# The reciprocal standard deviation of a layer norm computed on DVE alone, one slot sooner

## The diff under test

`sqrt_pair` on ACT goes. `rstd` no longer starts from ACT's root and a reciprocal: it makes a first guess from the bits of the variance (a shift, then a subtraction from a constant), and takes three Newton steps in place of two. It is called right after `stats`, at the end of the odd slot (and once ahead of the slots), where it was called in the even slot behind the first gate product.

```diff
-            def sqrt_pair(p):
-                A.wait_ge(mud, p + 1)
-                A.activation(pc[:, p % 2, 4:6], pc[:, p % 2, 2:4], Act.Sqrt).then_inc(sqa, 1)
...
-            sqrt_pair(0)
...
-                if t % 2 == 0 and 2 <= t + 2 < NT:
-                    if t >= 0:
-                        sqrt_pair((t + 2) // 2)
                 if t + 2 < NT:
                     center(t + 2)
...
                 y, x, z = q[:, 4:4 + k], q[:, 2:2 + k], q[:, 6:6 + k]
-                V.wait_ge(sqa, p + 1)
-                inc(V.reciprocal(y, y))
-                step()
-                for i in range(2):
+                step()
+                V.wait_ge(mud, p + 1)
+                inc(V.tensor_single_scalar(z.bitcast(I32), x.bitcast(I32), 1, Alu.logical_shift_right))
+                step()
+                inc(V.tensor_scalar(y.bitcast(I32), z.bitcast(I32), -1.0, float(0x5f3759df), Alu.mult, Alu.add))
+                step()
+                for i in range(3):
                     inc(V.tensor_mul(z, y, y))
                     step()
                     inc(V.tensor_mul(z, z, x))
                     step()
                     inc(V.tensor_scalar(z, z, -0.5, 1.5, Alu.mult, Alu.add))
                     step()
-                    if i == 0:
+                    if i < 2:
                         inc(V.tensor_mul(y, y, z))
                         step()
                     else:
                         V.tensor_mul(y, y, z).then_inc(rsd, 1)
...
             stats(0)
+            rstd(0)
...
                 if 0 <= t < NT:
                     glu(2 * t)
-                if t % 2 == 0 and 0 <= t + 2 < NT:
-                    rstd((t + 2) // 2)
...
                 if t % 2 == 1 and t + 3 < NT:
                     stats((t + 3) // 2)
+                    rstd((t + 3) // 2)
```

More of the change, by code:

```diff
@@ L11 @@
 I8 = mybir.dt.int8
+I32 = mybir.dt.int32
 Alu = mybir.AluOpType
@@ L226, in build_nc @@
     mud = sem("mean_ready_dve")
-    sqa = sem("sqrt_act")
     rsd = sem("rstd_dve")
```

## The program it belongs to

```python
xn = layernorm(x)                                   # (x - mean) / sqrt(var + 1e-5), D = 1024
# branch 1: gated depthwise convolution
h = xn @ W1 + b1; a, g = split(h, 2)                # 1024 -> 2048
conv = depthwise_conv(a * sigmoid(g), softmax(csw)) # 15 taps over the tokens
r1 = conv @ W2 + b2
# branch 2: feed-forward part with int8 activations and ternary weights
h = bit_linear(xn, w1)                              # 1024 -> 4096
h = silu(depthwise_conv3(h) + conv_b)
r2 = bit_linear(h, w2)                              # 4096 -> 1024
out = x + r1 + r2
```

## The kernel as it stood

| | |
|---|---|
| time, median of 3 runs | 1669.07 us (1668.96 to 1669.82) |
| the profiled execution: its own time, its span | 1670.93 us, 1669.4 us |
| spans of the 8 cores | 1651.3 to 1669.4 us |
| busy share of the span: PE, DVE, ACT, POOL | 85%, 70%, 55%, 21% |
| window 150 to 230 us: PE, DVE, ACT busy; DMA | 68.7, 54.8, 52.4 of 80 us; 266 GB/s |
| window 230 to 310 us: PE, DVE, ACT busy; DMA | 70.6, 56.9, 47.4 of 80 us; 270 GB/s |
| window 390 to 470 us: PE, DVE, ACT busy; DMA | 72.4, 62.4, 59.5 of 80 us; 248 GB/s |
| highest DMA rate in the page's 40 slices | 286 GB/s |
| chain of waits, 200 to 400 us: share of the loads of `fw2t` | 12.9% |

### Profiler output for the unedited kernel

How to read it: one execution, slowest core, us unless ns; L and a number is a source line. 1 busy time by engine, 2 the same in 40 slices (tenths; PEclk the granted TensorE clock), 3 DMA queues, 4 the chain that set the end, 5 groups by cost and what they waited for, 6 DMA issues and landing times.

```text
span 1669.4 us, 23724 instructions; the slowest of 8 cores (1651.3 to 1669.4 us)
## 1 busy us (share of the span) xinstructions
PE 1424.6 (85%) x7397; PEld 631.3 (38%) x7397; DVE 1167.4 (70%) x1772; ACT 926.0 (55%) x1352; POOL 347.6 (21%) x162
## 2 busy tenths in 40 slices
PE   0768987988899898689989989989989989989978
PEld 0323433444344443234434434434434434433333
DVE  5456776777877558777777777877877876876860
ACT  3356566586686545536546646646646636636621
POOL 0000110210210210141161061061061061061061
PEclk9978989999899889889999999999999999999999
DMA  9987887587786712001021021021021021011011
GB/s 266 194 206 241 286 269 246 197 253 231 236 264 213 224 64 101 26 0 51 1 76 51 1 76 51 1 76 51 1 76 51 1 76 51 1 50 51 1 51 63
DMA packets 79538, 184.75 MB, mean 111 GB/s; under 512 B 14243, under 2 KB 39091, under 8 KB 79414
## 3 DMA queue, kind: packets, MB, share of 16 engines
q1 hardware_dynamic: 42150, 124.60, 24.1%
q10 hardware_dynamic: 37264, 58.64, 11.3%
HBM read 140.35 MB, written 42.86 MB: 110 GB/s over the span
## 4 chain that ended last, share of the span: by engine, by line
PE 37%; DVE 26%; issue 15%; ACT 10%; DMA 8%; ACTq 2%; DVEq 1%; SPq 1%; POOL 0%; POOLq 0%
PE pb L1068 14%; PE pb L1120 13%; DVE h L955 5%; DVE h L849 5%; DVE h L852 4%; PE pb L1018 4%; PE pb L1054 4%; ACT h L552 2%; DVE n2T L964 2%; DMA stg<-fw1t 2%; ACT eo L653 2%; DVE bst L733 2%; DMA stg<-W 2%; DMA stg<-fw2t 2%; DMA scr_T<-wbf 1%
## 5 line engine op out<-in xcount | busy, mean ns | idle before, releaser
L1120 PE MATMUL pb<-q,n2T 128*128 128x512 fp8e4 x2048 | 485.7, 387 | 62.2 <-ACT n2T L637 23.6
L1068 PE MATMUL pb<-nTg,q 128*128 128x512 bf16 x2048 | 474.8, 380 | 35.6 <-DVE h L852 33.1
L1120 PEld LDWEIGHTS pb<-q,n2T 128*128 128x128 bf16 x2048 | 199.9, 99 | 328.7 <-issue 112.3
L849 DVE SCALAR_TENSOR_TENSOR h<-pb,cw,h 128x511 f32<-128x511 f32 x256 | 191.1, 746 | 183.8 <-ACT HL L556 183.0
L1068 PEld LDWEIGHTS pb<-nTg,q 128*128 128x128 fp8e4 x2048 | 195.6, 98 | 292.5 <-issue 78.6
L1018 PE MATMUL pb<-W1b,xnT 128*128 128x512 bf16 x1056 | 268.5, 413 | 0.0
L552 ACT ACTIVATE h<-pb,cb,cw 128x512 f32<-128x512 f32 x256 | 194.2, 770 | 49.8 <-PE pb L1068 49.8
L852 DVE SCALAR_TENSOR_TENSOR h<-pb,cw,h 128x510 f32<-128x510 f32 x256 | 191.5, 748 | 26.6
L408 POOL TENSOR_TENSOR h<-h,s2b 128x1024 f32<-128x1024 f32 x64 | 181.5, 2865 | 123.1 <-ACT s2b L642 123.1
L561 ACT ACTIVATE h<-h 128x1024 f32<-128x1024 f32 x128 | 135.3, 1057 | 118.9 <-DVE h L867 102.5
L389 POOL TENSOR_TENSOR xb<-xb,b2b_c 128x1024 f32<-128x1024 f32 x32 | 79.6, 2507 | 561.4 <-DMA xb<-xin 561.4
(11 more groups left out here) (106 smaller groups left out, 1130.3 us busy)
## 6 DMA issues: line engine op xcount, KB each, us to landing
stg<-fw1t SPq DMA_DIRECT2D x64, 512.0 KB, 6.5
stg<-fw2t SPq DMA_DIRECT2D x64, 512.0 KB, 6.5
xb<-xin ACTq DMA_DIRECT2D x32, 512.0 KB, 6.3
scr_r<-xb ACTq DMA_DIRECT2D x32, 512.0 KB, 3.7
rr<-scr_r SPq DMA_DIRECT2D x32, 512.0 KB, 4.8
out<-eo SPq DMA_DIRECT2D x31, 512.0 KB, 3.2
xr<-xin ACTq DMA_DIRECT2D x29, 512.0 KB, 7.0
scr_n<-nTs ACTq DMA_DIRECT2D x16, 512.0 KB, 6.5
```

Source lines behind the costliest of these rows:

```text
L849: inc(V.scalar_tensor_tensor(s[:, 1:512], bank[:, 0:511], cw[:, c, 1:2], s[:, 1:512], Alu.mult, Alu.add))
L1068: ins = T.matmul(bank[:], q1[:, k, c * 128:(c + 1) * 128], nTg[:, g % 2, k, :], start=(k == 0), stop=(k == KC - 1))
L1120: ins = T.matmul(pb[3 + 2 * i + b][:], n2T[:, hc, tt:tt + 128], q2[:, hc, b * 512:(b + 1) * 512], start=(hc == 0), stop=(hc == HCN - 1))
```

## Expected

The prediction took the even slots' serial chain after the statistics to bound the first stage: waits of 43 us at most could go, about 60% was kept, and 1669 less 26 gave 1643 us, 1624 to 1662 in 8 of 10 cases.

## On the chip

The edit saved 2.2% of the run time.

The changed kernel takes 1630.36 us (median of 4 runs, 1629.61 to 1634.97) against 1669.01 us: 38.7 us less, ratio 0.9776, 95% interval 0.9756 to 0.9797. The prediction was 1643 us with a range of 1624 to 1662. The profiled execution took 1634.97 us, its span is 1633.4 us.

A forecast was written before the change was run, and what follows sets the result against it.

The forecast's parts named there:

- The wait for the addition: First stage, even slots: TensorE's 23.2 us wait before the second product should go nearly whole, the addition starting 4.5 us after the statistics.
- The table loads: ACT, even slots: two 1.28 us loads removed; seven or eight conv slots times 2.8 us, some 20 us of 23.3, can go.
- The discount for DMA: Slots 2 to 15: weight loads on the chain, part of the gain only becomes DMA waiting; about 60% of 43 us taken.
- The way to the other side: First stage: 3.8 us of steps delay DVE's weight units and staging reuse, Pool additions stretch small operations; 1677 us; slower 0.07.
- the sum: First stage: the wait for the addition nearly whole plus some 20 us of the copy wait, 43 us at most.
- this stretching: First stage, in the way to the other side: Pool additions stretch the small operations; 16 pairs losing 0.5 us give 1677 us.
- 26 us: Whole kernel: the predicted gain, about 60% of 43 us at most, all from the first stage; 1669 less 26 is 1643 us.

## Review

### Why the prediction was right in direction and range, and too small

The main cause of the 38.7 us: nine small DVE operations per pair of tiles, each waiting for the one ahead of it, stood behind the gate product of the even slots, and in every second of these slots ahead of the residual addition, which TensorE waits for. They left that stretch; the fourteen that replace them stand earlier, where DVE had been waiting for the sigmoid, and ACT no longer loads tables for the root. At the new place they met no addition of GpSimd, TensorE waited less (23.8 us for the residual addition before, 7.9 us after, between 60 and 520 us, medians of the eight cores), and in the second half of the first stage, from the centering of token tile 18 to that of tile 32, its granted clock rose from 0.94 to 1.00. With the short operations put back alone, and no table load, the kernel lost 10 us of the gain by the ratios (13 by the medians); with the table loads put back alone, 8 us (10); with both, it took 1710 us, 79 us more than the changed one and 41 us more than the one before. So the new arithmetic by itself costs time, and the gain is that of the place and of the loads. With either part alone TensorE's wait for the addition stayed well under that of the kernel before (3.1 us with the loads back, 14.1 us with the operations back, 26.4 us with both), so the gain of the change is not a sum of two prices.

- **The wait for the addition.** The prediction saw that TensorE stood 3.46 us in the even slots of the second product because the Newton steps came first, and said that this wait would vanish. Right in the main: it went to 0.76 us in a slot compared one to one (3.88 us before), and about two thirds of it went over 460 us. The steps took 3.65 us ahead of the product, where 3.8 us was forecast. The addition starts 5.6 us after the statistics, where 4.5 was forecast, because two roundings of weight tiles, 1.42 us together, now stand in the way ahead of the gate product; before, they ran while DVE waited for the sigmoid. In the slot from which the prediction read the chain there was none.

- **The table loads.** The prediction took 20 us of the convolution's wait for ACT's copies out of PSUM as the price of the loads in the convolution slots. That step failed. With both loads put back the wait returned (23 to 29 us, against 11 to 16 us in the changed kernel), but in the second half of the stage the kernel took 199.9 us against 199.2: with the steps at their new place, the loads were off the path there. They cost 8 to 10 us, in the first half of the stage (tiles 3 to 18), where the weights stream in. Why they cost time there was not tested.

- **The discount for DMA.** The prediction kept only 60% of the waits, because the weight loads stood on the chain in the first half of the stage. The place was right: the first half gained 9.2 us of 248, the second 23.9 us of 223. The reason stays open: no run took the weight loads away. With the Newton steps put back the first half took 232.9 us against 238.8, but it began 3.9 us later and ended at nearly the same time, 299.6 against 300.8 us.

- **The way to the other side.** The prediction named it: the steps, put first, push DVE's weight units and so the reuse of the staging buffers. It is small: at most those 5.9 us, and about 1 us by the time at which the first half ends. Between 64 and 296 us DVE's reductions of the weights waited 21 to 29 us for their loads on the eight cores of the changed kernel, and 8 to 21 us with the steps put back, which fits it.

- **What the sum left out.** Two terms, which overlap. First the holds: in the kernel before, Newton steps were held by GpSimd's additions for 5 to 16 us on each core, in the changed one not at all. The prediction feared this stretching only after the change, though the trace of the kernel before had it, in the very slot that the prediction read, in a step of 2.07 us beside its neighbours of 0.16 (`323.34 2.07 DVE L753 TENSOR_TENSOR pc<-pc 128x2 f32<-128x2 f32 x1`). With GpSimd's additions cut to one column, the change is worth about 25 us instead of 38.7, so some 13 us hang on the holds; this is a difference of differences, since the cut frees other DVE operations too. Second the clock: the prediction counted waits and took the matmuls as given. In the second half of the stage 8.1 of 23.9 us came from TensorE's busy time (on one core 198.2 to 188.0 us for the same work, as the granted clock rose from 0.93 to 1.00). On the eight cores together, between the centering of tiles 3 and 32, 36 of 49 waits for the addition of over 0.5 us were followed by 3 us at a granted clock under 0.9 in the kernel before, 1 of 49 in the changed one, and 47 of 48 with both parts put back.

So the direction came from the right mechanism. That 26 us came as near to 38.7 as it did is in part luck: 20 us of the sum were taken for the price of something that was not on the path in half of the stage, a discount whose reason stays open came off it, and two terms were not in it. The terms above are stretches and kernels of their own and do not add up to 38.7 us exactly; the stretches do to within a few us (2.1 us before tile 3, then 9.2 and 23.9 us, against 33.9 us in the median span and 38.7 us in the slowest core's time).

### What to carry to other kernels

A chain of tiny dependent operations is priced by where it stands: look for a wait of the same engine to put it into, ahead of the thing that the busiest engine waits for. When TensorE's waits are counted, count the slower matmuls behind them too, and look at whether a tiny operation that takes 2 us lies under another engine's long one. Undo the parts of a change both singly and together: where either part alone is enough, single tests say that each is worth little.

### What the runs showed of the hardware

- Some DVE operations on two elements per partition that start while GpSimd adds two SBUF tiles of 128x1024 end when the addition ends: 2.06, 2.20, 2.24 and 2.26 us instead of 0.16. In the kernel before this befell all 32 products of two SBUF tiles and all 9 f32 operations with a constant that began so (over 0.3 us before the addition's end, eight cores), and none of the 15 reciprocals (0.15 us). Three additions in a row held three operations, one each. The Trainium skill, page "SBUF — State Buffer", section "SBUF: two separate sides", says that DVE and GpSimd share a port pair as an exclusive lock for the whole instruction, which a DVE operation takes in a 2-port mode or, against a GpSimd operation that reads SBUF, with two SBUF inputs, and that the other one "fully blocks"; the rows of the products agree, down to two elements. In which mode the operations with a constant ran no row shows.
- Long operations are held too, in both kernels: the rounding of a weight tile of 128x1024, 0.75 us alone, took 2.83 us in the median when it began under an addition. Others are not: the reductions of the weights kept a mean of 1.21 us in all kernels, and the gate product, which reads PSUM, 0.69 us.
- Behind waits of 3.88 and 3.77 us a block of sixteen matmuls took 5.07 and 6.57 us instead of 3.61, at a granted clock of 0.51 in the first 3 us of the one and of 0.54 over the other; but in slot 16 of the kernel before one behind 3.46 us took 3.61 us at a granted clock of 1.00.
- Small dependent DVE operations follow each other at 0.27 us, 0.16 us of it busy, the shift and the multiplications alike.
- A change of ACT's table cost 1.28 us and no more: in the kernel before the root began at 319.08 us behind a load that began at 317.79 us. The Trainium skill, page "ScalarE: Activation LUTs", section "What ACT_TABLE_LOAD costs", gives about 1283 ns for the load, as here, and about 2.66 us with a drain; no drain shows in these rows.
